# Attention scores as fp32r stacks, two heads in the row halves of the array, in a conditioned adapter and transformer block

**Profile.** How to read it: one execution, slowest core, us unless ns; L and a number is a source line. 1 busy time by engine, 2 the same in 40 slices (tenths; PEclk the granted TensorE clock), 3 DMA queues, 4 the chain that set the end, 5 groups by cost and what they waited for, 6 DMA issues and landing times.

```text
span 618.4 us, 8478 instructions
## 1 busy us (share of the span) xinstructions
PE 536.3 (87%) x2715; PEld 299.8 (48%) x2715; DVE 375.5 (61%) x709; ACT 250.3 (40%) x440; POOL 125.6 (20%) x111
## 2 busy tenths in 40 slices
PE   4999257178999889999999899999998999987896
PEld 4666146121334457743345677333365753324684
DVE  2443357086786667767965677778747777723322
ACT  1546332022664422156653311667413137672311
POOL 2211342150122003232220122224001220010131
PEclk9999668565999999999999999999999999999798
DMA  9996432970001691010028800100196001000000
GB/s 333 378 378 215 114 126 97 145 115 2 0 3 52 151 139 18 1 37 2 8 72 164 113 0 1 36 1 1 51 173 82 1 0 36 3 0 1 0 1 34
DMA packets 37521, 47.62 MB, mean 77 GB/s; under 512 B 6448, under 2 KB 34864, under 8 KB 35440
## 3 DMA queue, kind: packets, MB, share of 16 engines
q1 hardware_dynamic: 36912, 46.45, 31.3%
q0 software_dynamic: 576, 0.79, 0.5%
HBM read 37.62 MB, written 9.44 MB: 76 GB/s over the span
## 4 chain that ended last, share of the span: by engine, by line
PE 68%; DVE 15%; issue 6%; DMA 4%; ACT 2%; SPq 2%; POOL 1%; DVEq 0%; POOLq 0%; ACTq 0%
PE ps L634 9%; PE ps L733 9%; PE ps L659 8%; PE ps L649 7%; PE ps L483 5%; PE ps L738 4%; PE ps L715 4%; DVE negmax L1028 4%; PE ps L494 3%; PE ps L719 2%; PE ps L693 2%; PE ps L615 2%; ACT probs L832 2%; DMA kst<-qk_scr 2%; PE ps L704 1%
## 5 line engine op out<-in xcount | busy, mean ns | idle before, releaser
L1028 DVE TENSOR_REDUCE negmax<-ps 128x1 f32<-128x512 f32 x256 | 162.9, 683 | 65.8 <-PE ps L634 59.3
L832 ACT ACTIVATE probs<-ps 128x512 f32<-128x512 f32 x256 | 140.5, 597 | 111.3 <-PE ps L649 110.2
L634 PE MATMUL ps<-kst,qst 96*128 96x512 bf16 x256 | 97.9, 411 | 24.4 <-DMA kst<-qk_scr 16.0
L649 PE MATMUL ps<-qst,kst 98*128 98x512 bf16 x256 | 92.4, 391 | 6.8 <-ACT probs L832 4.6
L1209 POOL TENSOR_TENSOR acts<-act,acts 128x512 fp32r<-128x512 f32 x32 | 41.1, 1285 | 181.7 <-DVE acts L1104 181.7
L659 PE MATMUL ps<-probs,vaug 128*32 128x512 f32 x512 | 69.1, 612 | 3.8 <-ACT probs L832 3.8
L845 ACT ACTIVATE sg<-ps 128x512 f32<-128x512 f32 x32 | 19.1, 598 | 109.9 <-PE ps L738 109.9
L649 PEld LDWEIGHTS ps<-qst,kst 98*128 98x128 bf16 x256 | 23.3, 98 | 78.9 <-ACT probs L832 63.7
L634 PEld LDWEIGHTS ps<-kst,qst 96*128 96x128 bf16 x256 | 22.3, 100 | 72.0 <-DVE negmax L1028 40.6
L733 PE MATMUL ps<-ys,gw 128*128 128x512 f32 x128 | 40.4, 436 | 5.6 <-ACT ys L824 5.6
L1102 DVE TENSOR_TENSOR act<-ps,sg 128x512 f32<-128x512 f32 x32 | 22.1, 692 | 35.0 <-PE ps L738 35.0
(11 more groups left out here) (160 smaller groups left out, 705.9 us busy)
## 6 DMA issues: line engine op xcount, KB each, us to landing
dd_in<-in_L_cond_Wdd SPq DMA_DIRECT2D x8, 1024.0 KB, 7.6
dd_in<-in_L_cond_Wdu SPq DMA_DIRECT2D x8, 1024.0 KB, 7.1
qst<-qk_scr SPq DMA_DIRECT2D x48, 128.0 KB, 7.5
kst<-qk_scr SPq DMA_DIRECT2D x48, 128.0 KB, 10.7
qk_scr<-qs SPq DMA_DIRECT2D x4, 768.0 KB, 3.6
qk_scr<-ks SPq DMA_DIRECT2D x4, 768.0 KB, 4.0
xnat<-in_x SPq DMA_DIRECT2D x4, 512.0 KB, 6.0
out<-onat SPq DMA_DIRECT2D x4, 512.0 KB, 3.0
```

The lines of the kernel that those rows point to most:

```text
L634: pe.matmul(ps[:, bank, :], qst[0:KMAX, h, t * P:(t + 1) * P], kst[0:KMAX, h, :], start=True, stop=True).then_inc(max_ready, 1)
L649: pe.matmul(ps[:, 4 + t % 2, :], kst[0:KALL, 4 * g + j, kt * P:(kt + 1) * P], qst[0:KALL, 4 * g + j, :], start=True, stop=True).then_inc(s ...
L832: nc.scalar.activation(probs[:, s % NPR, j, :], ps[:, 4 + t % 2, :], ACT.Exp, scale=SCALE).then_inc(exp_done, 1)
L1028: nc.vector.tensor_reduce(negmax[:, h, t:t + 1], ps[:, bank, :], AX_X, ALU.max, negate=True).then_inc(max_read, 1)
```

**Starting point.**

| | us |
|---|---|
| time, median of three runs | 621.4 (620.51 to 622.02) |
| span of the profiled execution | 618.4 |
| TensorE busy | 536.3 (87%) |
| VectorE busy | 375.5 (61%) |
| ScalarE busy | 250.3 (40%) |
| GpSimd busy | 125.6 (20%) |

**Task.**

```python
def _L0_cond_ref(x, h_lang, Wd, bd, Wu, bu, Wdd, bdd, Wdu, bdu):
    dWd = ((h_lang @ Wdd.T + bdd) * 0.1).reshape(B, 128, 256)
    dWu = ((h_lang @ Wdu.T + bdu) * 0.1).reshape(B, 256, 128)
    down = relu(einsum('bld,bnd->bln', x, Wd + dWd) + bd)
    return x + einsum('bln,bdn->bld', down, Wu + dWu) + bu
...
def _attention(x, W_q, W_k, W_v, W_o):      # 16 heads of 16
    q, k, v = split(x @ W_q.T), split(x @ W_k.T), split(x @ W_v.T)
    attn = softmax(scale * einsum('bnqd,bnkd->bnqk', q, k), axis=-1)
    o = einsum('bnqk,bnkd->bnqd', attn, v)
    return o.transpose(0, 2, 1, 3).reshape(b, l, dm) @ W_o.T
...
x = x + a_alpha * _attention(_ada_rmsnorm(x, t, attn_gamma_w, attn_beta_w), W_q, W_k, W_v, W_o)
return x + f_alpha * _swiglu(_ada_rmsnorm(x, t, ffn_gamma_w, ffn_beta_w), gate_w, hidden_w, out_w, out_b)
```

**Patch.** q and k are cut into two fp32r parts each, and three products of parts make a stack of 48 rows (50 with the maxima). Two heads lie in one stack tile, one from partition 0, one from partition 64; their matmuls are issued one behind the other into two PSUM banks. One reduction of 128x1024 takes the maxima of both heads, out of banks 0 and 1, which are the only ones for maxima. The scores go round three banks (4, 5, 6) and are issued in pairs. The denominators no longer go through TensorE: VectorE transposes the 32x32 blocks of the output bank, divides there, and transposes back. The second feed-forward product moves from banks 6 and 7 to 3 and 7.

```diff
-        qk_scr = nc.dram_tensor("qk_scr", (2, 3, D, L), BF16).ap()
+        qk_scr = nc.dram_tensor("qk_scr", (2, 2, D, L), F32).ap()
...
-        Q_PARTS, K_PARTS = (0, 0, 1, 1, 0, 2), (0, 1, 0, 1, 2, 0)
-        KMAX, KALL = 6 * DH, 6 * DH + 2
-        kst = place("kst", [P, NH, L], BF16)
-        qst = place("qst", [P, NH, L], BF16)
+        Q_PARTS, K_PARTS = (0, 0, 1), (0, 1, 0)
+        KMAX, KALL, NPAIR = 3 * DH, 3 * DH + 2, NH // 2
+        kst = place("kst", [P, NPAIR, L], F32R)
+        qst = place("qst", [P, NPAIR, L], F32R)
...
-        qkf = [place("qf", [P, DC, L]), place("kf", [P, DC, L])]
-        qks = [place("qs", [P, 3, DC, L], BF16), place("ks", [P, 3, DC, L], BF16, at=dn_at)]
-        negmax = place("negmax", [P, NH, NT])
-        negrow = place("negrow", [16, G, 2, P], BF16)
-        negrest = place("negrest", [16, P])
+        qks = [place("qs", [P, 2, DC, L], F32R), place("ks", [P, 2, DC, L], F32R, at=dn_at)]
+        negmax = place("negmax", [P, G, 2, 2, NT])
+        negrow = place("negrow", [16, G, 2, P], F32R)
...
-        rden = place("rden", [P, NT, 4])
-        rden_rows = place("rden_rows", [P, NT, 4, 32])
+        rden = place("rden", [P, L // 32])
+        ut = place("ut", [P, L // 32, 32])
...
+        FFN_BANK = (3, 7)
...
 
-        LEAD, UNITS, STEPS = 30, 4, 4 * G
+        LEAD, UNITS, STEPS = 15, 2, 4 * G
...
             units = range(0, LEAD) if step < 0 else range(LEAD + UNITS * step, LEAD + UNITS * step + UNITS)
             found = []
             for m in units:
-                if m < NT * NH:
+                if m < NUNIT:
                     found.append(("unit", m))
-                if m >= 17 and (m - 17) % 16 == 0 and (m - 17) // 16 < G:
-                    found.append(("turn", (m - 17) // 16))
+                if m >= PER_TURN and m % PER_TURN == 0 and m // PER_TURN <= G:
+                    found.append(("turn", m // PER_TURN - 1))
             return found
...
-        for g, halves in enumerate(((8, 9, 10, 12, 14), (16, 17, 18, 19, 20), (24, 25, 26, 27, 28))):
-            for h, name in zip(halves, ("ucopy", "den", "recip", "rec", "oscale")):
-                at = IN_ATT.setdefault(h, [])
-                at.insert(1 if at == ["squares"] else 0, f"{name}{g}")
-        MID = ["bank_left", "ucopy3", "outp0", "den3", "recip3", "outp1", "rec3", "oscale3", "outp2", "outp3", "va0", "va1",
+        for g in range(G - 1):
+            IN_ATT.setdefault(8 * g + 8, []).insert(0, f"uturn{g}")
+            IN_ATT.setdefault(8 * g + 9, []).insert(0, f"unorm{g}")
+        MID = ["bank_left", "uturn3", "outp0", "unorm3", "outp1", "outp2", "outp3", "va0", "va1",
                "xtwo", "vcopy0", "back_sum", "va2", "va3", "back_rows", "vcopy1", "back_low", "before0", "gate0", "before1",
...
+                    pairs = slice(half * HH // 2, half * HH // 2 + HH // 2)
                     sp.wait_ge(parts_stored[w], 16 * f + 16)
                     for slot, part in enumerate(parts):
-                        src = qk_scr[w, part, half * P:(half + 1) * P].rearrange("(h d) l -> d h l", d=DH)
-                        sp.dma_start(st[DH * slot:DH * slot + DH, heads], src).then_inc(stack_loaded[half], 16)
+                        for e in range(2):
+                            src = qk_scr[w, part, half * P:(half + 1) * P].rearrange("(p e d) l -> e d p l", e=2, d=DH)[e]
+                            row = 64 * e + DH * slot
+                            sp.dma_start(st[row:row + DH, pairs].bitcast(F32), src).then_inc(stack_loaded[half], 16)
 
                 def stacks(f, first):
                     for w in range(2):
...
-                                sp.dma_start(qst[row:row + 1, 4 * g:4 * g + 4, :], negrow[:, g, part, :]).then_inc(max_loaded[g % 2], 16)
+                                for e in range(2):
+                                    row = 64 * e + KMAX + part
+                                    sp.dma_start(qst[row:row + 1, 2 * g:2 * g + 2, :].bitcast(F32),
+                                                 negrow[8 * e:8 * e + 8, g, part, :].bitcast(F32)).then_inc(max_loaded[g % 2], 16)
...
                     kind, m = entry
-                    e = number[entry]
-                    bank = e % 2
-                    if e >= 2:
-                        pe.wait_ge(max_read, NENT * b + e - 1)
+                    n = number[entry]
+                    if n >= 1:
+                        pe.wait_ge(max_read, NENT * b + n)
                     if kind == "turn":
-                        pe.wait_ge(max_read, NENT * b + number[("unit", 16 * m + 15)] + 1)
-                        pe.transpose(ps[0:16, bank, 0:P], negmax[:, 4 * m:4 * m + 4, :].rearrange("p h t -> p (h t)"),
-                                     ident[:]).then_inc(max_ready, 1)
+                        pe.transpose(ps[0:16, 0, 0:P], negmax[:, m].rearrange("p e q t -> p (e q t)"), ident[:]).then_inc(max_ready, 1)
                         return
-                    h, t = divmod(m, NT)
-                    if h % HH == 0 and t == 0:
-                        pe.wait_ge(stack_loaded[h // HH], 192 * b + 192)
-                    pe.matmul(ps[:, bank, :], qst[0:KMAX, h, t * P:(t + 1) * P], kst[0:KMAX, h, :],
-                              start=True, stop=True).then_inc(max_ready, 1)
+                    p, t = divmod(m, NT)
+                    if p % (NPAIR // 2) == 0 and t == 0:
+                        pe.wait_ge(stack_loaded[p // (NPAIR // 2)], 192 * b + 192)
+                    for e in range(2):
+                        rows = slice(64 * e, 64 * e + KMAX)
+                        mm = pe.matmul(ps[:, e, :], qst[rows, p, t * P:(t + 1) * P], kst[rows, p, :], start=True, stop=True)
+                    mm.then_inc(max_ready, 1)
 
                 def s_before(f, first, i):
                     for entry in BEFORE[i]:
                         maxima(f, entry)
 
-                def score(b, s, j):
+                def scores(b, s, i):
 
                     g, kt = divmod(s, 4)
-                    if kt == 0 and j == 0:
-                        pe.wait_ge(max_loaded[g % 2], 64 * b + 32 * (g // 2) + 32)
-                    t = 4 * s + j
+                    if kt == 0 and i == 0:
+                        pe.wait_ge(max_loaded[g % 2], 128 * b + 64 * (g // 2) + 64)
+                    t = 4 * s + 2 * i
                     if t >= 2:
                         pe.wait_ge(exp_done, 64 * b + t - 1)
-                    pe.matmul(ps[:, 4 + t % 2, :], kst[0:KALL, 4 * g + j, kt * P:(kt + 1) * P], qst[0:KALL, 4 * g + j, :],
-                              start=True, stop=True).then_inc(score_ready, 1)
+                    for e in range(2):
+                        rows = slice(64 * e, 64 * e + KALL)
+                        pe.matmul(ps[:, 4 + (t + e) % 3, :], kst[rows, 2 * g + i, kt * P:(kt + 1) * P], qst[rows, 2 * g + i, :],
+                                  start=True, stop=True).then_inc(score_ready, 1)
 
                 def values(b, s):
 
                     g, kt = divmod(s, 4)
                     pe.wait_ge(exp_done, 64 * b + 4 * s + 4)
                     if kt == 0 and g >= 1:
-                        pe.wait_ge(u_copied, G * b + g)
+                        pe.wait_ge(u_turned, G * b + g)
                     for j in range(4):
                         mm = pe.matmul(ps[32 * j:32 * j + 32, 7, :], vaug[:, kt, 4 * g + j, :], probs[:, s % NPR, j, :],
                                        start=(kt == 0), stop=(kt == 3), skip_group_check=True)
                     mm.then_inc(pv_done, 1)
-
-                def s_den(b, g):
-
-                    pe.wait_ge(u_copied, G * b + g + 1)
-                    if g >= 1:
-                        pe.wait_ge(o_scaled, G * b + g)
-                    for t in range(NT):
-                        mm = pe.transpose(ps[:, 6, t * P:(t + 1) * P], u[:, t * P:(t + 1) * P], ident[:])
-                    mm.then_inc(den_ready, 1)
-
-                def s_rec(b, g):
-
-                    pe.wait_ge(rden_spread, G * b + g + 1)
-                    for t in range(NT):
-                        mm = pe.transpose(ps[:, 6, t * P:(t + 1) * P], rden_rows[:, t, :, :].rearrange("p j r -> p (j r)"), ident[:])
-                    mm.then_inc(rec_ready, 1)
 
                 def s_outp(b, g):
                     pe.wait_ge(o_hi, G * b + g + 1)
...
 
                     found = entries(s) if found is None else found
-                    for j in range(4):
-                        score(b, s, j)
-                        for entry in found[j:j + 1] if j < 3 else found[3:]:
+                    for i in range(2):
+                        scores(b, s, i)
+                        for entry in found[:1] if i == 0 else found[1:]:
                             maxima(b, entry)
-                        if j == 1 and s >= 1:
+                        at_half(2 * s + i)
+                        if i == 0 and s >= 1:
                             values(b, s - 1)
-                        if j % 2:
```

(146 more changed lines are left out.)

21 lines of the change are left out of this document (7 added, 14 removed).

**Effect.** The edit cost 7.0% of the run time.

The changed kernel takes 665.6 us (median of four runs, 662.5 to 691.8) against 621.1 us: a ratio of 1.070, 95% interval 1.067 to 1.074. The forecast was 573 us, in 545 to 602. One execution among the four, at 691.8 us, ran at a lower clock and is left out of the ratio. The profiled execution took 662.5 us, with a span of 660.7 us.

The account below looks back on a forecast made before the run. TensorE, busy 536 of 618 us, was taken as the bound; 58 us from paired products plus 14 us from transposes made 72 us at most, two thirds (48 us) coming through: 573 us, range 545 to 602.

Parts of the forecast that it names:

- 256 times 0.225, some 58 us, leave TensorE.: Score and maxima matmuls: with fp32r pairs running at once in row halves, a pair costs one product, saving some 58 us.
- I count two thirds of the 72 us as coming through.: Whole kernel: of at most 72 us of TensorE time saved, 48 us were to shorten the run.
- The rival: product and reduction alternate, 0.54 us exposed a unit, 643 us.: Maxima in one buffer: 128 units expose product and signalling, 70 us come back, 643 us; slower at all: 0.08.
- Transposes gone, 14 us: Normalisation: 32 sets of two transposes per group of heads, 0.44 us each, leave TensorE, 14 us.
- third bank, half a microsecond a step: Steps without maxima, paced by ScalarE: third score bank takes back at most half a microsecond of the wait before exponentials.
- Row halves that do not overlap, 612 us.: Score and maxima pairs: without overlap, two thirds of 58 us, 39, are lost, leaving 612 us; no separate chance given.
- VectorE 163 us to 155.: Maxima reductions on VectorE: 256 of 683 ns become 128 of about 1.2 us, 163 us against 155, hardly a relief.

**Why the prediction was wrong.**

The main cause of the 44 us lost is that two heads became one entry in TensorE's and VectorE's program: their products adjacent in the row halves, one reduction for both, one buffer. With the row halves, the shared reduction and the pairwise order all taken out, and fp32r stacks, third score bank and normalisation on VectorE kept, the kernel took 612.5 us (its products over the full rows gave sums of two heads' scores); with them it takes 665.6. That is 53 us, and the rest of the change gains some 8 (612.5 against 619.8 to 621.1 for the kernel before).

- *"256 times 0.225, some 58 us, leave TensorE."* This step failed. The two fp32r products do run at once in the row halves, and the matmuls' busy time fell by 51 us. But between full-row products a pair is not cheaper: 5.44 us for a feed-forward chunk (128 hidden units) with two pairs, against 5.06 before. The row halves do this by themselves: with a bank and a 512-wide reduction for each head, and two heads still to an entry, a chunk took 5.44 us in row halves and 5.11 over full rows. The pair's weight loads start only with the pair, and the load of the full-row product that follows comes 0.43 us after the pair's start, where it came 0.23 us after the start of two full products. The Trainium skill, "TensorEngine Tiling (Array Packing)", section "Key Properties", says that a change of tiling mode, not of tile alone, drains TensorE. The trace is in line with it: a pair starts 0.09 us later behind the feed-forward's products than two full products did, and the next full-row load stands 0.25 us, put down to issue; a drain as such it does not show.

- *"I count two thirds of the 72 us as coming through."* In sum none did. In the attention steps it is not the number of TensorE cycles that decides, but how products and reductions interleave. Before, a score product lay between two products for maxima, and VectorE took six reductions without a gap, two heads in 1.23 us. After, TensorE stood 1.16 us behind a reduction and then VectorE 0.60 us behind the next products: 1.83 us for two heads. The stretch from a result to the next q products went from 41.1 to 46.9 us a sequence. Ahead of the feed-forward, the two entries for maxima that precede its first product became four heads; TensorE, in order, stood 4.31 us for the first pair's reduction, and that stretch went from 15.4 to 17.4 us; with single heads, and products over the full rows, it took 13.8. The order of single heads against that of pairs, with products over full rows, reductions of 512 and two banks in both kernels, is worth 33.7 us (646.2 to 612.5). A pairwise order with one entry, not two, ahead of the feed-forward was not tried.

- *The rival: product and reduction alternate, 0.54 us exposed a unit, 643 us.* The mechanism is there, and its price a unit was near: VectorE idles 0.60 us before a reduction, and its idle time before reductions rose by 49 us, against the 70 said. What it was added to, 573 us, was wrong. The kernel before with 1024-wide maxima of one buffer, and so two heads to an entry, took 671.4 us. Two banks put back into the changed kernel alone gave nothing in sum (676.6 us): products and reductions still came two at a time and in the row halves, the turn was as long (129.7 us against 129.8), and the last sequence lost 15 us at a lower granted clock.

- *Transposes gone, 14 us; third bank, half a microsecond a step.* Each showed where it acts: from the q products to the output projection a sequence takes 17.3 us instead of 19.0. It did not reach the end: the normalisation on VectorE and the third bank, put alone into the kernel before, took 621.0 us, ratio 1.001 (0.999 to 1.003), as the time came back in other stretches.

- *Row halves that do not overlap, 612 us.* The condition did not hold: two products in the row halves take 0.50 us together. With the products over the full rows and all else as changed, the kernel took 675.1 us.

- *VectorE 163 us to 155.* Right: 156.8 us, 1225 ns a reduction.

- Not foreseen: the clock. A turn of the loop had a mean granted clock of 1.00 before, 0.93 after, and 1.00 again with single heads over full rows: with TensorE busy for 79% of the span instead of 87%, stretches at the lower of its two levels (1.2 and 2.4 GHz) appear inside the loop, one of them from within the 4.31 us for which it stood. They make part of the losses above; the runs do not separate them from the waits. The shares of row halves, shared reduction and order don't add up either (row halves or shared reduction undone alone gave no gain). Row halves in an order of single heads were not tried, so what they cost there is open.

**What to carry to other kernels.**

Where one in-order engine makes what another reads, ask what stands between two of its productions before halving their number. Larger units with fewer buffers turn an overlap into an alternation, and two half-filled products at once gained nothing here with full ones before and after them. Where a unit of work doubles, a constant that counts units, as that of the entries ahead of the feed-forward, doubles what stands in line there. Busy time that leaves an engine is a gain only if the next wait was for that engine.

**What the runs showed of the hardware.**

- Two 48-row fp32r products in the two row halves take 0.50 us together, two in full rows 0.63; but 0.43 us pass from their start to the next full-row weight load, against 0.23 behind two bf16 products of 96 rows.
- A 1024-wide maximum takes 1225 ns. One of 512 takes 683 ns, but where they follow each other they start 0.60 to 0.61 us apart, 1.22 us for two: the wide one saves next to nothing (162.9 us busy to 156.8 in all), and it came with 0.60 us of idle time.
- A block transpose of 128x512 on VectorE takes 714 ns out of PSUM, a copy of that shape out of PSUM 687.
- With a bank and a 512-wide reduction for each head put back into the changed kernel, the last sequence ran at a granted clock of 0.72 on the mean and took 122.0 us, where the changed kernel took 107.2 at 0.90. Why it did not come back to the higher level there, the runs do not show.
